# Eight-core mamba, experts, feed-forward and attention kernel: the first feed-forward and q/k/v are moved into the second mamba's block

## What was changed

The feed-forward and q/k/v of sequence 0, with its spill and the first stack load, go into block two; `q_stack` and `k_stack` live through both blocks, and the split parts of q and k of sequence 0 take the memory of `w_in` and `xa`. Block three starts with the attention's products, and all eight experts of sequence 1 stand beside the first attention. The feed-forward in block two is "direct": four banks in PSUM, and ScalarE takes the gate from them with Silu in place of a copy by VectorE and one Silu over all. The feed-forwards of block three use three banks in place of two. There is no common list any more: every block has streams (`l` mamba; `x` experts, feed-forward, q/k/v; in block three `m` products, `a` the angles, `o` sums and outputs, `x` the rest), and for every engine a string says how many steps of which stream come next.

```diff
-def run(order, **parts):
-    for name, *args in order:
-        if name in parts:
-            parts[name](*args)
+def weave(engine, block, streams, parts):
+    queues = {k: [x for x in q if x[0] in parts] for k, q in streams.items()}
+    runs = WEAVE.get(block, {}).get(engine)
+    picks = [k for r in runs.split() for k in r[0] * int(r[1:])] if runs else serial(streams, parts)
+    out = [queues[k].pop(0) for k in picks]
+    return out
+WEAVE = {
+    "second": {
+        "dve": "x1 l1 x1 l1 x1 l1 x1 l1 x1 l5 x1 l6 x10 l3 x5 l1 x1 l3 x5 l1 x1 l3 x5 l1 x1 l3 x5 l1 x1 l4 x6 l3 "
+               "x5 l1 x1 l1 x1 l1 x1 l1 x1 l1 x1 l1 x1 l6 x10 l1 x2 l2 x2 l2 x2 l1 x1 l1 x1 l1 x1 l1 x1 l2 x2 l1 "
+               "x1 l2 x3 l1 x2 l1 x3 ",
+        "act": "x1 l1 x1 l1 x1 l17 x2 l5 x1 l1 x1 l1 x1 l2 x1 l1 x1 l2 x1 l2 x1 l1 x4 l1 x2 l3 x3 ",
...
+        "pool": "l15 x1 l1 x3 l1 ",
+    },
+    "third": {
...
+        "act": "x2 a1 x1 a4 x1 a1 x1 a3 x1 a2 x1 a3 x1 a2 x1 a3 x1 a2 x1 a3 x1 a2 x7 a5 x1 a7 x1 a19 x1 a5 x7 a34 "
+               "x8 ",
+        "pool": "a11 x4 a21 ",
+    },
+}
...
+    rest = moe_steps() + [("stack", 1)] + ffn_steps(0) + qkv_steps() + [("stack", 2), ("stack", 3)]
+    for seq in range(2):
+        rest += [("t_bias", seq), ("t_out", seq), ("t_out_add", seq)] + ffn_steps(1 + seq)
+    return {"m": make, "a": angles, "o": out, "x": rest}
...
+                    def ffn_gate(n, m):              # on ScalarE
+                        w = ffn[n][1]
+                        if w.direct:
+                            tables.use(SILU)
+                            act.wait_ge(gate_mm, n * FH + m + 1)
+                            act.activation(w.g[:, m], w.bank[:, m % w.banks], ACT.Silu).then_inc(gate_taken, 1)
...
+                    if not att and qkv:              # on SyncE, at the end of block two
+                        sp.wait_ge(stack_loaded, 2 * len(PAIRS) * 16)
...
-        block_of(mamba_moe_order(True, True), mamba=1, moe=0, direct=True)
+        beside = FfnScratch(h1_flat, pb[:, 0:4], pd, direct=True)
+        block_of("second", {"l": mamba_steps(), "x": moe_steps() + ffn_steps(0) + qkv_steps() + [("stack", 0)]}, mamba=1, moe=0,
+                 direct=True, ffn=((0, beside),), qkv=QkvScratch(0, qk_part_0, h1_flat, mt[:], pf, pd))
...
-        early = FfnScratch(att["score"][:, 0].rearrange("p h j t -> p (h j t)"), pa[:], pa[:])
-        later = FfnScratch(h1_flat, pf, pd)
-        block_of(attention_order(), moe=1, ffn=((0, early), (1, later), (0, later), (1, later)),
+        later = FfnScratch(h1_flat, pb[:, 0:3], pd)
+        block_of("third", attention_streams(), moe=1, ffn=((1, later), (0, later), (1, later)),
+                 qkv=QkvScratch(1, att["qk_part"][:], h1_flat, mt[:], pf, pd), att=att)
```

More of the change, by code:

```diff
@@ L157, in mamba_moe_order @@
[L157 to L168, removed]
-    for n in range(NS):
[L170 to L194, removed]
@@ new lines, in run @@
+def run(engine, block, streams, **parts):
+    for name, *args in weave(engine, block, streams, parts):
+        parts[name](*args)
+def weave(engine, block, streams, parts):
[3 more added lines that the diff above has]
+    out = [queues[k].pop(0) for k in picks]
+    assert not any(queues.values()), (engine, block)
+    return out
@@ new lines, in serial, with mamba_steps @@
+def serial(streams, parts):
+    return [k for k in streams for x in streams[k] if x[0] in parts]
+WEAVE = {
+    "second": {
[8 rows of a table added]
+    },
+    "third": {
[11 rows of a table added]
+    },
+}
+def mamba_steps():
+    s = [("x_stats",), ("x_rstd",), ("u_stats",), ("u_norm",), ("ln_turn",), ("in_x", 0), ("in_x", 1), ("conv", 0), ("in_x", 2),
+         ("conv", 1), ("in_x", 3), ("conv", 2), ("gate_mm", 0), ("conv_silu", 0), ("gate_silu", 0), ("gate_mm", 1), ("conv", 3),
+         ("conv_silu", 1), ("gate_silu", 1), ("conv_silu", 2), ("conv_silu", 3), ("x_proj",), ("skip",), ("dt_proj",),
+         ("gate_mm", 2), ("gate_mm", 3), ("sp_exp", 0), ("sp_exp", 1), ("sp_log", 0), ("sp_log", 1), ("sp_inv", 0), ("sp_inv", 1),
+         ("gate_silu", 2), ("gate_silu", 3), ("b_row", 0), ("c_row", 0), ("decay", 0), ("decay", 1)]
+    for n in range(NS):
+        s += [("u", n)]
+        s += [("c_row", n)] if n else []
+        s += [("b_row", n + 1)] if n + 1 < NS else []
+        s += [("scan", n)]
+        s += [("decay", n + 2)] if n + 2 < NS else []
+        s += [("weigh", n)]
+    return s + [("y_gate",), ("out",), ("hand", 0), ("hand", 1)]
@@ L197, in moe_steps @@
 def moe_steps():
[L199 to L202, removed]
+    s = [("w_1_load", 0), ("w_2_load", 0), ("w_1_load", 1), ("w_2_load", 1)]
+    s += [("h_stats",), ("h_rstd",), ("h_norm",), ("logit_mm",), ("logits",), ("rank",), ("route_turn",), ("seed",)]
@@ L203, in moe_steps @@
+    ups = lambda e: [("up", e, f) for f in range(FE)]
+    s += ups(0) + [("w_1_load", 2), ("silu", 0)]
     for e in range(E):
@@ L206, in moe_steps @@
         if e + 3 < E:
-            s += [(0, ("w_1_load", e + 3))]
-        s += [(1.7, ("down", e, j)) for j in range(J)] + [(0, ("mix", e, 0)), (0, ("mix", e, 1))]
+            s += [("w_1_load", e + 3)]
+        s += [("down", e, j) for j in range(J)] + [("mix", e, 0), ("mix", e, 1)]
         if e + 1 < E:
-            s += [(0, ("silu", e + 1))]
+            s += [("silu", e + 1)]
         if e + 2 < E:
-            s += [(0, ("w_2_load", e + 2))]
+            s += [("w_2_load", e + 2)]
     return s
@@ L229, in attention_order @@
-def attention_order():
-    groups = 2 * NG
[L234 to L290, removed]
@@ new lines, in ffn_steps, with qkv_steps @@
+    s = [("ffn_stats", n), ("ffn_rstd", n), ("ffn_norm", n), ("ffn_take", n)]
+    s += [("ffn_gate", n, m) for m in range(FH)] + [("ffn_silu", n)]
+    s += [("ffn_up", n, m) for m in range(FH)] + [("ffn_down", n, j) for j in range(J)]
+    return s
+def qkv_steps():
+    s = [("t_stats",), ("t_rstd",), ("t_ln",), ("t_take",)]
+    for j in range(J):
+        s += [("t_qkv", j)] + ([("t_squares", j - 1)] if j else [])
+    return s + [("t_squares", J - 1), ("t_sizes",), ("t_norm",), ("t_turn", 0), ("t_turn", 1), ("spill",)]
@@ new lines, in attention_streams @@
+def attention_streams():
+    groups = 2 * NG
+    make = [("t_make", h, t) for h in range(groups * HG) for t in range(J)]
+    angles, out, loads = [], [], []
+    for g in range(groups):
+        h = g * HG
+        angles += [("t_log", h + hh) for hh in range(HG)] + [("t_diff", h + hh) for hh in range(HG)]
+        angles += [(x, g, hf) for x in ("t_tanh", "t_atan", "t_log1", "t_weigh") for hf in range(2)]
+        out += [("t_sum", g, 0), ("t_sum", g, 1), ("t_keys", g, 0), ("t_sum", g, 2), ("t_sum", g, 3), ("t_keys", g, 1),
+                ("t_values", g), ("t_o_turn", g), ("t_o_norm", g)]
+    rest = moe_steps() + [("stack", 1)] + ffn_steps(0) + qkv_steps() + [("stack", 2), ("stack", 3)]
+    for seq in range(2):
+        rest += [("t_bias", seq), ("t_out", seq), ("t_out_add", seq)] + ffn_steps(1 + seq)
+    return {"m": make, "a": angles, "o": out, "x": rest}
@@ L470, in gate_bank, with block_of @@
             return pb[:, c] if c < 2 else pa[:, 3 - c]
-        def block_of(order, mamba=None, moe=None, direct=False, ffn=(), qkv=(), att=None, starts=False):
+        def block_of(name, streams, mamba=None, moe=None, direct=False, ffn=(), qkv=None, att=None, starts=False):
             with nc.Block() as block:
@@ L484, in _ @@
                             sp.dma_start(dst, src).then_inc(first_loaded, 16)
-                        for dst, src in ((w_in[:], io["w_in"]), (w_x[:], io["w_x"]), (w_dt[0:DTR, :], io["w_dt"]),
+                        for dst, src in ((w_in, io["w_in"]), (w_x[:], io["w_x"]), (w_dt[0:DTR, :], io["w_dt"]),
                                          (pick[0:6 * NS, :], io["pick"]), (w_op[:], io["w_op"])):
@@ L507, in w_2_load, with spill @@
                         sp.dma_start(w_2[:, e % 2], io["w_2"][:, e]).then_inc(w_2_loaded[e % 2], 16)
-                    def spill(q):
-                        sp.wait_ge(parts_ready, 2 * (q + 1))
-                        sp.dma_start(parts_dram[q], qkp[:]).then_inc(spilled, 16)
-                        sp.wait_ge(spilled, 16 * (q + 1))
+                    def spill():
+                        sp.wait_ge(parts_ready, 2)
+                        sp.dma_start(parts_dram[qkv.seq], qkv.parts).then_inc(spilled, 16)
+                        sp.wait_ge(spilled, 16)
                     def stack(i):
@@ L522, in stack @@
                             rows = slice(n * DH, (n + 1) * DH)
-                            sp.dma_start(att["q_stack"][rows], src[a, i % 2]).then_inc(stack_loaded, 16)
-                            sp.dma_start(att["k_stack"][rows], src[b, KD + i % 2]).then_inc(stack_loaded, 16)
-                    run(order, w_1_load=w_1_load, w_2_load=w_2_load, spill=spill, stack=stack)
+                            sp.dma_start(q_stack[rows], src[a, i % 2]).then_inc(stack_loaded, 16)
```

(70 more changed lines are left out.)

146 lines of the change are left out of this document (70 added, 76 removed), and 11 rows, old and new, of the table WEAVE.

## The computation

```python
# x: (16, 512, 256)
x = x + moe_layer(mamba_layer(ln(x)))      # mamba: 16 states, scan over 512 tokens, 512 channels
                                           # moe: 8 experts, 256 -> 512 -> 256, top 2 by router, all experts computed
x = x + ffn(ln(x))                         # silu(x Wg) * (x Wu) Wd, 256 -> 768 -> 256
q, k, v = split(ln(x) @ w_qkv.T + b_qkv)   # 16 heads of 16
cos = l2norm(q) @ l2norm(k).T              # 512 x 512 per head
s = (1 + arccos(clip(cos))) ** (-3.2)
k_t = s / rowsum(s) / colsum(s)
x = x + (k_t / rowsum(k_t)) @ v @ w_out.T + b_out
x = x + ffn(ln(x))                         # the same weights as above
```

## The kernel as it stood

| | before |
|---|---|
| median of 3 runs (lowest to highest) | 1118.66 us (1118.52 to 1120.48) |
| span of the profiled execution, slowest core | 1118.1 us |
| spans of all cores | 1112.1 to 1118.1 us |
| busy: TensorE matmuls | 651.1 us, 58% |
| busy: VectorE | 786.2 us, 70% |
| busy: ScalarE | 604.4 us, 54% |
| busy: GpSimd | 236.4 us, 21% |
| chain that ended last | ScalarE 21%, TensorE 17%, VectorE 12%, issue 6%, DMA 2% |

### Profiler output for the unedited kernel

How to read it: one execution, slowest core, us unless ns; L and a number is a source line. 1 busy time by engine, 2 the same in 40 slices (tenths; PEclk the granted TensorE clock), 3 DMA queues, 4 the chain that set the end, 5 groups by cost and what they waited for, 6 DMA issues and landing times.

```text
span 1118.1 us, 6195 instructions; the slowest of 8 cores (1112.1 to 1118.1 us)
## 1 busy us (share of the span) xinstructions
PE 651.1 (58%) x2072; PEld 352.2 (32%) x2072; DVE 786.2 (70%) x862; ACT 604.4 (54%) x450; POOL 236.4 (21%) x96
## 2 busy tenths in 40 slices
PE   4711111369988862699986777857152535455277
PEld 2200000234654442447652443433110212123044
DVE  4699999778999998443644467686975686583432
ACT  1752222037655530112112798894979999999400
POOL 0225555202255443000101103031112030311000
PEclk9755555678999986689997898978565668688579
DMA  8000000020212000201174061000350070000000
GB/s 250 1 0 0 0 0 0 1 76 19 64 50 76 19 1 0 76 2 55 38 121 105 19 76 19 0 1 0 83 50 0 8 68 0 0 1 19 0 1 19
DMA packets 18287, 36.76 MB, mean 33 GB/s; under 512 B 2104, under 2 KB 12864, under 8 KB 17872
## 3 DMA queue, kind: packets, MB, share of 16 engines
q1 hardware_dynamic: 18256, 36.38, 15.3%
HBM read 32.17 MB, written 4.19 MB: 33 GB/s over the span
## 4 chain that ended last, share of the span: by engine, by line
ACT 21%; PE 17%; DVE 12%; issue 6%; DMA 2%; POOL 1%; SPq 1%; DVEq 0%; ACTq 0%
ACT score L1081 4%; ACT score L1076 4%; PE pb L1245 3%; ACT score L1071 3%; ACT score L1086 3%; ACT log_m L1060 3%; DVE n_c L851 2%; ACT L97 2%; PE pb L1257 2%; PE pb L1273 2%; DVE score L837 2%; DMA w<-in_w 1%; POOL score L1127 1%; ACT score L1062 1%; PE pa L1283 1%
## 5 line engine op out<-in xcount | busy, mean ns | idle before, releaser
L1003 ACT ACTIVATE decay<-delta_dx,neg_a 128x511 f32<-128x511 f32 x128 | 81.8, 709 | 136.1 <-DVE state L647 133.6
L1127 POOL TENSOR_TENSOR score<-score,log_m 128x2048 f32<-128x2048 f32 x16 | 73.1, 4566 | 364.1 <-ACT score L1062 364.1
L647 DVE TENSOR_TENSOR_SCAN state<-decay,state 128x2048 f32<-128x2048 f32 x32 | 143.7, 4491 | 1.1
L1245 PE MATMUL pb<-mt,w 128*128 128x512 f32 x256 | 122.4, 614 | 9.9 <-DMA w<-in_w 9.9
L1257 PE MATMUL pb<-w,h 128*128 128x256 f32 x512 | 124.2, 401 | 5.7 <-issue 5.7
L1342 PE MATMUL pb<-score,v_n 128*32 128x512 f32 x256 | 46.2, 887 | 124.6 <-DVE v_n L864 124.6
L1257 PEld LDWEIGHTS pb<-w,h 128*128 128x128 f32 x512 | 103.9, 203 | 28.7 <-issue 14.1
L97 ACT ACT_TABLE_LOAD x58 | 74.4, 1283 | 67.8 <-PEq L441 66.2
L1114 POOL TENSOR_TENSOR y<-y,state 128x1024 f32<-128x1024 f32 x30 | 71.0, 2366 | 132.7 <-DVE state L647 132.7
L851 DVE TENSOR_REDUCE n_c<-score 128x4 f32<-128x2048 f32 x32 | 71.6, 2279 | 35.8 <-ACT score L1086 35.8
L837 DVE TENSOR_SCALAR score<-pa 128x512 f32<-128x512 f32 x128 | 81.0, 683 | 10.9 <-PE pa L1331 9.4
(11 more groups left out here) (201 smaller groups left out, 1107.2 us busy)
## 6 DMA issues: line engine op xcount, KB each, us to landing
w<-in_w SPq DMA_DIRECT2D x32, 512.0 KB, 3.5
q_stack<-qk_parts SPq DMA_DIRECT2D x32, 128.0 KB, 8.3
k_stack<-qk_parts SPq DMA_DIRECT2D x32, 128.0 KB, 8.9
qk_parts<-qk_part SPq DMA_DIRECT2D x2, 1536.0 KB, 5.5
xa<-in_x SPq DMA_DIRECT2D x2, 512.0 KB, 3.4
w_in<-in_w_in SPq DMA_DIRECT2D x1, 1024.0 KB, 7.7
out<-x_res SPq DMA_DIRECT2D x2, 512.0 KB, 2.9
w_gate<-in_w_gate SPq DMA_DIRECT2D x1, 768.0 KB
```

What stands on the lines that cost most here:

```text
L647: dve.tensor_tensor_scan(out=flat, data0=decay[:, n % 2].rearrange("p c t -> p (c t)"), data1=flat, initial=0.0, op0=ALU.mult, op1=ALU.add ...
L1003: last = act.activation(decay[:, n % 2, c, 1:], delta[:, c, 1:], ACT.Exp, scale=neg_a[:, c, n:n + 1])
L1127: pool.tensor_tensor(s, s, att["log_m"][:, h % 2], ALU.subtract).then_inc(diff_pool, 1)
L1245: last = pe.matmul(bank, w_1[:, e % 2, k, f * P:(f + 1) * P], mt[:, k], start=k == 0, stop=k == KD - 1)
```

## A guess before measuring

It took VectorE to bound the second mamba, three nearly full engines the first attention, ScalarE the second, and a serial chain the end: 225 + 268 + 6 + 265 + 258 = 1022 us, between 990 and 1055.

## Timing with the edit

Change in run time: -3.3%.

| | before | changed |
|---|---|---|
| median of 3 runs (lowest to highest) | 1118.66 us (1118.52 to 1120.48) | 1088.73 us (1086.45 to 1089.52) |
| ratio on record, 95% interval | | 0.967 (0.962 to 0.971) |
| ratio of the two medians above | | 0.973 |
| span of the profiled execution | 1118.1 us | 1087.0 us |
| busy: TensorE, VectorE, ScalarE | 651.1, 786.2, 604.4 us | 635.3, 776.9, 615.2 us |

The kernel became 29.9 us faster (2.7% by the two medians; the ratio on record, 0.967, lies somewhat lower, and its whole interval says faster); 97 us were forecast.

What follows compares the result with a forecast made beforehand.

Steps and rivals of the forecast that it cites:

- The head: Start of block three: first feed-forward, q/k/v, half of second sequence's experts, before attention's first logarithm; 158 us become about 6.
- The second mamba's block: Block two, at VectorE's pace: moved work adds about 25 us, the exposed end some 18; 225 becomes near 268 us.
- The exposed end: End of the second mamba's block: last turns, spill and first stack load show, some 18 us.
- The first attention: Block three, with all experts beside it: TensorE about 227 us, ScalarE 230, VectorE 215, overlapping imperfectly; 265 us against 252.
- The second attention: Block three, after the first attention, at ScalarE's pace: stays at 184 us.
- The end: Serial close of the kernel, with the last feed-forward a chain in which no engine is full: stays at 74 us.

Runs made afterwards that it cites:

- the last four kernels: Second chip: the changed kernel unaltered, 1120.4 us; it with half the experts' matmuls in block two, 1094.1, or three, 1103.4; with second attention's products before last sums, 1126.3.

## Afterwards

### Why the prediction was wrong: the right direction, a third of the size

**The head.** Forecast: 158 us with no full engine become about 6. Measured 156 to 8. This step held, and it is the whole source of the gain. That it depends on the first feed-forward and q/k/v going into the mamba's block, and not on the experts' move, was shown by leaving them in a block of their own: 1183.7 us, beside 1129.7 for the kernel before on that chip.

**The second mamba's block: the step that failed.** Forecast: VectorE gets 32 us of moved work, some 8 of its 17 idle us are filled, so this costs 25 us; the last turns (the transposes of q and k), the spill and the stack load show 18; the block grows by 43 us, to 268. It grew by 80, to 306 us. The work itself was sized right (VectorE's busy time rose by 32 us, TensorE's by 53). Three terms were not.

1. No VectorE idle time was filled. It lay in the prelude (11 of 60 us) and at the end (6 of 20); during the scans VectorE was busy 145.5 of 146 us. From the first scan to its last turn the block grew by 35 us for the 32 of work. That is 10 over the forecast.
2. The exposed end. After VectorE's last turn at 504 us nothing but DMA works until the barrier at 531, 27 us; with spill and stack load taken out, on another chip, this part was 25 us shorter. The 18 us had included the turns, which alone were 9. That is 9 over the forecast.
3. The start, put at nothing. The first scan came 18 us later, with VectorE's work before it unchanged (48.8 and 48.6 us). ScalarE held two experts' Silus between the halves of the softplus, and VectorE waited 10.4 us for it; the other 8 are several shorter waits for ScalarE and TensorE, whose causes were not taken apart (the granted clock there was 0.76, before 0.83). The prediction did not look at the prelude. The 10 us are not free to take away: with the softplus first the scans began 10 us earlier than in a kernel with the old order on the same chip, and the last one came 8 us later, since VectorE then waited 34 us for the experts' second layer, and not 17.

**The first attention.** Forecast: it grows by 13 us, from 252 to 265, because three engines are nearly full there. With the stage counted from the first logarithm to the last exponential it grew by 20, from 245 to 265; so the equal number is in part a matter of where the stage is cut. The reason came out narrower than forecast. ScalarE was sized well (230 us forecast, 227 measured), TensorE and VectorE were not (227 and 215 forecast, 201 and 184 measured). ScalarE's busy time rose by 22 us: five more experts' Silus (10 us) and nine more table loads (12 us, from 16 to 25), while its idle time stayed about the same (41 and 38 us). TensorE's matmuls follow each other without a gap for 90 us there, at a granted clock of 1.00 (2.4 GHz), but ScalarE is busy 89.45 of the same 90. On another chip, with the granted clock there at 0.89, TensorE did hold the stage: it took 279 us, and 264 with half of the experts' matmuls left out. Those 264 are what it took on the first chip with all of them. So on the first chip ScalarE and the fixed orders set this stage, and TensorE, though full, added next to nothing; the kernel with half of the matmuls was not run on it.

**The second attention.** Forecast: it stays. It took 213 us instead of 193. Its first logarithm waited 16.4 us. The spill of the second sequence was issued only 22 us before the first attention's last exponential (781.7 and 803.6 us), where before it had 53 us (798.8 and 852.1). The stack load landed at about 809 us, and the products then stood behind the last sums of the first attention, which TensorE ended at 816.8. Moving the products ahead of the sums did not help: the wait fell to 7 us and a new one of 14 us came behind it, 6 to 7 us slower in all. The other 4 us are three more waits of ScalarE for VectorE, of 1.8, 1.4 and 0.4 us, which the kernel before does not have in this stage. The prediction had treated the first attention's length and its hand-over as independent.

**The end.** Forecast 74 us, measured 70.

The misses add up to the 65 us between 1022 and the span of 1087: 38 in the mamba's block, 2 in the head, 7 in the first attention and 20 in the second, 2 more where the two are cut, less 4 at the end.

**The main cause of the measured outcome** is then: 148 us of a stage without a full engine went away, and 117 came back. 80 of these came in the mamba's block, which was already at VectorE's pace and had no room: 35 us for 32 us of VectorE's work, 27 us of transfer behind a barrier, 18 us of a later start. 20 came in the first attention, from ScalarE's added Silus and table loads, and 20 in the second, 16 of them at the change of the sequence; the end gave 3. What stays open is how much of the 18 us could be kept with another order of all three engines; one order was tried.

**The gain is not a property of the kernel alone.** On another chip the changed kernel took 1120.4 us beside 1124.8 for the kernel before, a gain of 0.4%. In every run of it there one die was granted less than the other: 16 us faster than before on the die at 0.744, 4 us on the one at 0.726, where the first chip had 0.76 on both. The two stages that took the moved work lengthened most, to 183 and 279 us from 169 and 265, with VectorE and ScalarE equally busy. Leaving out half of the experts' matmuls in the mamba's block brought the scans back to 168 us on that chip, and leaving out half of those beside the first attention brought that stage back to 264: there, the experts' matmuls cost each of the two stages 15 us. The kernel before lost only 6 us on that chip. Its mean granted clock fell less (0.755 and 0.768, beside 0.770 and 0.774); it was not traced there. Whether the lower clock belongs to the chip or to the time at which it was measured the runs do not tell.

### What to carry to other kernels

Before adding up the idle time of the engine that takes moved work, see where in the stage it lies: idle time in a prelude or at a barrier takes nothing, and then the work costs its full busy time. A transfer whose user stands behind a barrier is paid in full; count it from the last computing step to the barrier. A stage in which two engines are full takes the time of the slower one: here ScalarE at a granted clock of 1.00, TensorE at 0.89. So a change that fills stages with matmuls is worth measuring on more than one chip, and its table loads are worth counting.

### What the runs showed of the hardware that was not expected

The granted clock under the same gapless matmuls differed between the chips and between dies. All eight cores of the chip of the result ran the experts beside the first attention at 1.00; core 4:

```profile
580.00:670.00 90.00, 90.00 (x324) 61.02 (x323) 48.06 (x68) 89.45 (x42) 9.11 (x2) 1.00 0.39 78
```

On the chip of the last four kernels the same steps stood at 0.92 on the cores of one die and at 0.89 on the other, here core 4:

```profile
595.00:685.00 90.00, 90.00 (x279) 57.31 (x278) 44.49 (x64) 80.08 (x37) 9.08 (x2) 0.89 0.26 68
```

The first stretch is at the upper of the two levels, 1.2 and 2.4 GHz; the means of the second are 8 and 11% below it. The mean of one first-layer matmul was 592 ns in the first window and 653 ns in the second.

The Trainium skill, page "TensorE: Matmul & The Clock Gate", section "Seeing it yourself", tells of a peak-current limit that takes a whole die to 13/16 of the clock, 0.81, once three of its cores run dense matmuls. The chip of the last four kernels goes in that direction (0.89 and 0.92 by dies), though not to 0.81; the chip of the result, with all eight cores dense and at 1.00 for 90 us, does not agree, and the measurement decides.

A switch of ScalarE's tables cost 1.3 us from the end of one activation to the start of the next: the one before ended at 788.01, the load starts at 788.03, the next activation at 789.32 us. The Trainium skill, page "ScalarE: Activation LUTs", section "What ACT_TABLE_LOAD costs", has the same 1283 ns for the load and adds 1380 ns of drain; the load agrees with the traces, the drain does not show in them.
